# Self-attention keys loaded from within the projections, and the wait for the second queries' stores moved

**Profiler page.** One profiled execution on the slowest core, in us unless ns is written; L12 is line 12 of the kernel. 1 busy time (PEld: TensorE's weight loads), 2 busy tenths in 40 slices (PEclk: granted clock), 3 DMA queues, 4 the chain that ended last, 5 costly groups with the idle time before them and its releaser, 6 DMA issues. The chain is left out here.

```text
span 809.5 us, 11908 instructions; the slowest of 8 cores (793.2 to 809.5 us)
## 1 busy us (share of the span) xinstructions
PE 755.5 (93%) x4592; PEld 512.4 (63%) x4592; DVE 448.4 (55%) x656; ACT 383.7 (47%) x718; POOL 409.6 (51%) x234
## 2 busy tenths in 40 slices
PE   7999998999999999998999998899799999998994
PEld 4888886854444444345889796656665666654783
DVE  2345442687887878755444322654477676315653
ACT  4423422026666666675644421354424666664651
POOL 4311011426988778862445374556233667783540
PEclk9999999999999999999999999999999999999998
DMA  7997789541234421302645055552799173002620
GB/s 194 258 270 208 188 231 238 133 93 34 65 88 93 94 66 28 104 2 75 200 141 171 22 200 115 149 154 48 160 209 200 36 173 105 2 1 67 202 84 28
DMA packets 55545, 99.75 MB, mean 123 GB/s; under 512 B 5430, under 2 KB 30902, under 8 KB 52406
## 3 DMA queue, kind: packets, MB, share of 16 engines
q1 hardware_dynamic: 55484, 98.95, 47.4%
HBM read 76.45 MB, written 22.28 MB: 122 GB/s over the span
## 5 line engine op out<-in xcount | busy, mean ns | idle before, releaser
L1166 POOL TENSOR_TENSOR attn_pair<-attn_prob 128x768 f32<-128x768 f32 (+1 forms) x95 | 193.3, 2042 | 108.3 <-ACT attn_prob L1556 90.2
L1556 ACT ACTIVATE attn_prob<-attn_ps_t 128x384 f32<-128x384 f32 (+1 forms) x384 | 181.6, 525 | 106.6 <-PE attn_ps_t L1381 102.8
L1644 DVE TENSOR_REDUCE attn_mx<-sums 128x1 f32<-128x1024 f32 x132 | 157.9, 1216 | 54.5 <-PE sums L1329 53.7
L1381 PEld LDWEIGHTS attn_ps_t<-attn_early_q_st,attn_early_k_st 99*128 99x128 f32 x512 | 79.5, 188 | 95.6 <-ACT attn_prob L1556 79.8
L1381 PE MATMUL attn_ps_t<-attn_early_q_st,attn_early_k_st 99*128 99x384 f32 (+1 forms) x512 | 135.8, 356 | 3.5 <-ACT attn_prob L1556 2.8
L1329 PE MATMUL sums<-attn_early_k_st,attn_early_q_st 96*128 96x512 f32 x264 | 83.2, 404 | 1.5 <-DVE attn_mx L1644 1.4
L2132 DVE TENSOR_TENSOR ff_h_lo<-ff_h,ff_h_hi 128x384 fp32r<-128x384 f32 (+1 forms) x32 | 35.5, 1110 | 54.7 <-ACT ff_h L2106 54.7
L2154 POOL TENSOR_TENSOR ff_w_lo<-feed_attn,ff_w_hi 128x1024 fp32r<-128x1024 f32 x16 | 41.7, 2612 | 42.6 <-ACT ff_w_hi L2092 39.3
L860 DVE SCALAR_TENSOR_TENSOR ctx_t_lo<-ctx_ps_y,columns,ctx_t_hi 128x512 fp32r<-128x512 f32 (+1 forms) x36 | 26.3, 736 | 65.6 <-ACT ctx_t_hi L821 65.6
L821 ACT ACTIVATE ctx_t_hi<-ctx_ps_y,columns 128x512 fp32r<-128x512 f32 (+1 forms) x36 | 24.4, 679 | 71.6 <-DMA k_lo<-ctx_t_lo 35.1
L290 POOL MEMSET attn_early_k_st<- 3x4096 f32 (+1 forms) x4 | 17.5, 4366 | 77.8 <-DVE ctx_t_lo L860 72.0
(11 more groups left out here) (288 smaller groups left out, 1519.6 us busy)
## 6 DMA issues: line engine op xcount, KB each, us to landing
attn_early_k_st<-k_hi SPq DMA_DIRECT2D x64, 256.0 KB, 7.6
k_hi<-ctx_t_hi SPq DMA_DIRECT2D x32, 256.0 KB, 5.6
k_lo<-ctx_t_lo SPq DMA_DIRECT2D x32, 256.0 KB, 10.1
attn_early_k_st<-k_lo SPq DMA_DIRECT2D x32, 256.0 KB, 7.6
feed_attn<-in_L_xattn_W SPq DMA_DIRECT2D x16, 512.0 KB, 7.5
feed_attn<-in_L_xattn_w SPq DMA_DIRECT2D x16, 512.0 KB, 4.4
piece_stage<-in_ctx SPq DMA_DIRECT2D x8, 512.0 KB, 4.9
ctx_x<-in_ctx SPq DMA_DIRECT2D x3, 1024.0 KB, 10.0
```

What stands on the lines that cost most here:

```text
L1166: ops.tensor_tensor(pair[:, pair_slot(n), :], prob[:, slot_of(u, 2 * p), :], prob[:, slot_of(u, 2 * p + 1), :], ALU.add).then_inc(done, 1)
L1381: mm = nc.tensor.matmul(to, k_slot(slot)[0:ROWS, g, k * P:(k + 1) * P], q_st[0:ROWS, slot, g * queries:(g + 1) * queries], start=True, sto ...
L1556: nc.scalar.activation(prob[:, slot_of(u, k), j * BANK:(j + 1) * BANK], ps_t[:, j, 0:BANK], ACT.Exp, scale=SCALE).then_inc(exp_done, 1)
L1644: nc.vector.reduce_max(mx[:, u % 2, n:n + 1], tile, AX.X).then_inc(s_done, 1)
```

**Timings so far.**

- median of 3 runs: 812.04 us
- profiled execution, its own time: 811.48 us
- span of the slowest core (core 7) in the profile: 809.5 us
- spans of the 8 cores: 793.2 to 809.5 us
- busy in the span: PE, DVE, POOL, ACT: 93%, 55%, 51%, 47%
- loads of self-attention keys, first one issued: 493.18 us
- SyncE's wait at the end of `query2`, for the store q_lo<-query_t_lo: 2.7 us
- PE's waits in 470 to 600 us for the self attention's keys: 4.1 us in 2 waits (longest 2.8 us)

**Computes.**

```python
def _xattn_layer0(x, ctx):                       # no mask
    q, k, v = x @ Wq + bq, ctx @ Wk + bk, ctx @ Wv + bv
    x = x + softmax(q k^T / sqrt(32)) v @ Wo + bo
    return x + gelu(x @ W1 + b1) @ W2 + b2

def _layer1(x, memory, mask):
    x = layernorm(x + mha(x, x, sa_qw, sa_kw, sa_vw, sa_ow, mask), g1, be1)      # self attention
    x = layernorm(x + mha(x, memory, ca_qw, ca_kw, ca_vw, ca_ow), g2, be2)       # cross attention
    return layernorm(x + relu(x @ w1 + b1) @ w2 + b2, g3, be3)
```

**Patch.**

`self_attend` makes the `KeySlots` of the self attention ahead of the projections and gives them to `project`. There SyncE, once it has issued the stores of q and k and all weights are split, waits for the stores of groups 0 and 1 of q and k and issues the loads of the keys of units 0 and 1; this is while TensorE works on the values. The attention block loads only the queries of these units, and queries and keys of units 2 and 3 as before. The semaphores of these slots that only the attention uses are still made there (`keys_alone`, `set_semaphores`). For the block `query2`, the stores of the three groups count on one lasting semaphore; the block no longer waits for it, and `load_queries` in the cross attention waits for all of them (96) instead.

```diff
--- before.py
+++ after.py
@@ -231,7 +231,7 @@
 
     SLOTS = 3
 
-    def __init__(self, nc, tag, parts, heads, top, queries, downwards=False, sem=None, together=False):
+    def __init__(self, nc, tag, parts, heads, top, queries, downwards=False, sem=None, together=False, keys_alone=False):
         self.nc, self.parts, self.heads = nc, parts, heads
         self.size = 4 * heads * parts[0].shape[1]
         self.bottom = top - self.SLOTS * self.size
@@ -247,10 +247,16 @@
         self.query_bottom = self.bottom - 4 * self.SLOTS * columns
         self.queries, self.direct = queries, False
         self.q_st = nc.alloc_sbuf_tensor_at(f"{tag}_q_st", [P, self.SLOTS, columns], F32R, offset=self.query_bottom) if self.outside else None
+        if not keys_alone:
+            self.set_semaphores(sem)
+        self.weights_loaded = sem("weights_loaded") if self.outside else None
+        self.tile_at = self.query_bottom - 64
+        self.stored = [sem("q_stored")] if self.outside and heads == 4 else []
+
+    def set_semaphores(self, sem):
+
         self.q_loaded = [sem(f"q_loaded{s}") for s in range(self.SLOTS)]
         self.minus_done = sem("minus_done")
-        self.weights_loaded = sem("weights_loaded") if self.outside else None
-        self.tile_at = self.query_bottom - 64
 
     def at(self, slot):
 
@@ -280,6 +286,8 @@
 
         rows = slice(u * self.heads * HD, (u + 1) * self.heads * HD)
         self.queries_begun = u + 1
+        if self.direct:
+            sp.wait_ge(self.stored[0], 32 * self.SLOTS)
         for part, at in ((parts[0], 0), (parts[0], 1), (parts[1], 2)):
             sp.dma_start(q_st[at * HD:(at + 1) * HD, u % self.SLOTS, :].bitcast(F32).rearrange("d (g q) -> d g q", g=self.heads),
                          part[rows, :].rearrange("(g d) q -> d g q", d=HD)).then_inc(self.q_loaded[u % self.SLOTS], 16)
@@ -470,7 +478,7 @@
         sp.dma_start(self.at(i), self.weights[i].rearrange("(k p) n -> p k n", p=P)).then_inc(self.loaded[i], 16)
 
 
-def project(nc, const, tag, chunks, width, mats, mask=None, turned=False, row_loads=(), side=None, fill=(), early=None, direct=None, stock=None):
+def project(nc, const, tag, chunks, width, mats, mask=None, turned=False, row_loads=(), side=None, fill=(), early=None, direct=None, stock=None, first_keys=None):
 
 
 
@@ -565,7 +573,7 @@
         wiped = core.sem("wiped")
         tile_ready = core.sem("tile_ready")
         tile_done = core.sem("tile_done")
-        t_stored = [core.sem(f"t_stored{s}") for s in range(KEPT)]
+        t_stored = direct.stored * KEPT if direct else [core.sem(f"t_stored{s}") for s in range(KEPT)]
         mask_tiles = MaskTiles(nc, core, mask, const) if mask is not None else None
         early_b_row = mask_tiles.m_in[:, 0, 0:D].bitcast(F32) if early else None
         block = stack.enter_context(nc.Block())
@@ -666,10 +674,16 @@
                     sp.wait_ge(t_stored[m * early.heads * HD // P], keys_done * 32)
                     early.load(sp, m)
                     early.load_queries(sp, m, mats[3].outputs, early.q_st)
+            if first_keys:
+                assert nc.sbuf_base <= first_keys.bottom and N == 3 and is_t[1]
+                sp.wait_ge(w_done, KT * len(staged))
+                for u in range(2):
+                    sp.wait_ge(t_stored[u], 2 * 32)
+                    first_keys.load(sp, u)
             if side:
                 side.sync(sp, fill["turned"])
                 side.sync(sp, fill["end"], hold=True)
-            for g in range(1 if direct else 0, KEPT):
+            for g in range(0 if direct else KEPT):
                 wait_from(sp, t_stored[g], ts_before(N) * 32)
             for loaded in rows_loaded:
                 sp.wait_ge(loaded, 16)
@@ -1033,9 +1047,14 @@
         early_units = keys.begun if keys else 0
         if keys:
             assert keys.bottom == nc.sbuf_top and keys.SLOTS == SLOTS
-            core.sems += [sem for sems in keys.loaded for sem in sems] + keys.q_loaded + [keys.minus_done]
-            q_memory = core.sbuf("query_memory", [P, SLOTS, COLS], F32R, side="right")
-            assert nc.sbuf_top == keys.query_bottom
+            if not keys.outside:
+                keys.set_semaphores(core.sem)
+            core.sems += [sem for sems in keys.loaded for sem in dict.fromkeys(sems)]
+            if keys.outside:
+                core.sems += keys.q_loaded + [keys.minus_done, *keys.stored]
+            if keys.outside:
+                core.sbuf("query_memory", [P, SLOTS, COLS], F32R, side="right")
+                assert nc.sbuf_top == keys.query_bottom
             if AHEAD:
                 core.sbuf("early_maxima", [P, 16], side="right")
                 assert nc.sbuf_top == keys.tile_at
@@ -2296,16 +2315,18 @@
         def self_attend(S, width, side=None, keys=None, stock=None):
 
             tag = f"_{S}"
+            first_keys = KeySlots(nc, "attn1_early", [k[:, 0:S] for k in k1], 4, nc.sbuf_top, OWN, downwards=True,
+                                  sem=lambda name: lasting(nc, f"attn1_early_{name}"), together=True, keys_alone=True) if side else None
             with ExitStack() as shared:
                 v1 = shared.enter_context(nc.sbuf_tensor(f"v1{tag}", [P, S // P, D], F32)) if side else values
                 project(nc, const, f"self{tag}", [row_tiles[s // P:(s + width) // P] for s in range(0, S, width)], width, [
                     Matrix("T", t["sa_qw"], t["sa_qb"], OWN, q1, live=const["live"][:]), Matrix("T", t["sa_kw"], t["sa_kb"], S, k1),
-                    Matrix("V", t["sa_vw"], t["sa_vb"], S, v1)], side=side, fill={"turned": 2, "end": 2}, stock=stock)
+                    Matrix("V", t["sa_vw"], t["sa_vb"], S, v1)], side=side, fill={"turned": 2, "end": 2}, stock=stock, first_keys=first_keys)
                 wq = tuple(shared.enter_context(nc.sbuf_tensor(f"wq{part}{tag}", [P, KT, D], F32R)) for part in ("hi", "lo")) if side else None
                 with joined(f"1{tag}"):
                     vectors = NormVectors(nc, shared, f"close{tag}", t["g1"], t["be1"])
                     attention(nc, const, f"attn1{tag}", [k[:, 0:S] for k in k1], q1, v1, OWN, t["sa_ow"], t["sa_ob"],
-                              own, masked=True, ahead=(t["ca_qw"], *wq) if side else None, probs=4, pairs=2 if side else 3, side=side,
+                              own, masked=True, keys=first_keys, ahead=(t["ca_qw"], *wq) if side else None, probs=4, pairs=2 if side else 3, side=side,
                               fill={"start": 2, "tiles": [1, 0, 1, 0], "steps": [0, 0, 1, 0, 1, 0, 0, 0, 0, 0, 0, 0], "end": 0}, vectors=vectors, after=ACT.Sqrt)
                     close_attention(nc, const, f"close{tag}", own, OWN_TILES, vectors, side=side, fill=(1, 0), keys=keys)
                 project(nc, const, f"query2{tag}", [row_tiles[:OWN_TILES]], OWN, [
```

**Outcome.** Run time went down by 1.0%.

Over 12 runs each, the changed kernel takes 805.31 us (median) and the kernel before 813.74 us; the ratio is 0.990, with a 95% interval of 0.9876 to 0.9924, that is 6 to 10 us less. The prediction was 805.4 us (range 801.5 to 810.5).

The account below looks back on a forecast made before the run. The prediction took TensorE, busy for 93% of the span, as the bound, standing still at block boundaries for transfers. Terms -2.7 - 1.5 - 1.6 - 0.8 = -6.6 us took 812.0 to 805.4 us, range 801.5 to 810.5.

Parts of the forecast that it names:

- The wait for the keys: Start of self attention: TensorE's 2.75 us wait for keys before the first scores goes, as keys land during the values' projection: -2.7 us.
- The clock lost by that wait: Self attention, side product behind the first scores: with no gap it runs at full clock, about 3.2 instead of 4.8 us: -1.5 us.
- The wait for the stores: End of second queries: block ends with VectorE at 581.74, TensorE starts near 582.2 instead of 583.8: -1.6 us.
- The rival: Earlier loads and SyncE's new wait push back piece loads or queries 1; TensorE waits, loses clock later; time near 814 us.
- The clock behind it: Start of cross attention, after the shortened gap: full clock gains first tiles and product up to 1.7 us, half counted: -0.8 us.
- the reason given for counting only half: Cross attention's first tiles and product: the maxima on VectorE set part of the pace, so -0.8 of up to 1.7 us.
- reading the sum from the slowest core alone: Whole kernel: the terms' sum of -6.6 us is carried to the end, since all blocks stand in series.

**Why the prediction was right, and what it left out.**

The time fell by 1.0% (0.990, interval 0.9876 to 0.9924; 805.31 us against 813.74). The prediction said 805.4 us from a base of 812.0, 0.8% less, and its four terms came from the rows of the slowest core, core 7. The main cause of the outcome is that the keys of units 0 and 1 are already in place when the self attention begins: with this part of the change alone the ratio was 0.9947 (0.9904 to 0.999), the mean span of a core fell by 3.4 us, and on every core the first scores came 6.6 to 6.7 us after the block's first matmul, where the kernel before needed 6.7 to 9.8 us. The moved wait for the stores has a share almost as large: with it alone the mean span of a core fell by 2.3 to 2.9 us (intervals within 1.5 to 4.0), while its ratio for the slowest core, 1.002 (0.978 to 1.026), could not resolve it. Core 7 itself gained 6.3 us from the self attention's first matmul to the cross attention's second pass (119.2 to 112.9), close to the sum of 6.6 that was predicted for it.

- **The wait for the keys, said to be worth 2.7 us.** On core 7 the first scores come 3.1 us earlier within the block, and the row that carried the wait has none left. With the loads of the same keys put back as mere traffic, beside keys that were there early, the first scores still came after 6.6 to 6.7 us on four cores, so it was the keys that were waited for, and the queries alone are in time.
- **The clock lost by that wait, said to be worth 1.5 us.** Core 7 needed 12.8 us from the first scores to the second pass before and 11.3 us after, at a granted clock of 0.59 (partly at 1.2 GHz) and of 1.00 in the stretch behind the first scores. This is 1.5 us, as forecast. Before, only cores 2 and 7 paid it, which stood 2.8 us; core 0 stood 2.6 us and paid nothing. With only the wait for the stores moved, one core paid it after 2.4 us and one after 2.5 us, so the length of the standstill alone does not decide. With 12 more filling matmuls put into the kernel before, in place of the standstill, the stretch was 11.2 to 11.3 us on four cores, at up to 88% DMA share against 94% in the slow stretch before, so contention of that size slows nothing; on three of the four the keys may have been in time anyway, so this supports the clock as the cause more than it proves it. The Trainium skill, "TensorE: Matmul & The Clock Gate", Part 1, names two states of this clock, 1.2 and 2.4 GHz, and says that how busy TensorE has recently been sets them. The trace agrees on the levels: the matmuls of the side product started 0.43 us apart in the slow stretch and 0.23 us apart in the same place after the change.
- **The wait for the stores, said to be worth 1.6 us.** The gap on core 7 went from 2.8 to 1.05 us, 1.7 us, and is 1.0 to 1.1 us on every core with only this wait moved too; VectorE's last eviction ends the block, 0.3 us ahead of TensorE's start. The rival, that the moved wait would push back later loads and TensorE with them, did not come: SyncE waits 1.2 us or less for these stores now, and TensorE for no queries.
- **The clock behind it, said to be worth 0.8 us.** The size came out, 0.9 us on core 7 (27.3 to 26.4 us to the cross attention's second pass), but partly by luck, and the reason given for counting only half did not hold. All of it was gained at the start: the window there went from 0.72 to 1.00, and after 20 us core 7 was 1.6 us ahead. Then the clock fell in a place where it had stayed at 1.00 before (0.53 over 3 us), and 0.8 us was lost again. The maxima on VectorE took nothing of the gain up to there. Why the clock fell at the later place is open. On cores 4, 5 and 6 this stretch became 1.6 to 3.9 us shorter.
- **What was given back.** On core 7 0.9 us, which was not forecast: the wait for the keys of the last unit, which are still loaded only when a slot is free, grew from 1.36 to 2.23 us. Over all eight cores this wait was 1.3 us on average before and after, so it is the spread between cores and no cost of the change.
- **The step that failed: reading the sum from the slowest core alone.** The prediction treated the piece loads (they feed the side products) only as something that might be pushed back. In the kernel before they already stood behind 1.15 MB of keys (two units of three 192 KB loads): on core 5 they took 13.9 and 13.6 us to land, ScalarE waited for them ahead of its exponentials, TensorE stood 4.1 us, and the next 6 us ran at a clock of 0.51. Core 4, whose wait for a piece was only 1.1 us, was late mostly for other reasons: 1.5 us ahead of its first scores, 2.2 us for the last unit's keys, and a clock of 0.50 over the first 6 us of the cross attention, behind a gap of 2.5 us. These two cores needed 122.7 and 121.8 us for the stretch in which core 7 needed 119.2, and took 11.0 and 10.9 us less after the change. So more than one kind of stall stood behind the maximum over the cores, and the change removed those at the first scores, behind the pieces and at the stores: over the eight cores the stretch took 111.6 to 122.7 us before and 110.9 to 113.0 after. With the same key loads put back as mere traffic, the piece stall came back on one core (4.3 us of standstill, 54.4 us from the self attention's second pass to its end, where the changed kernel needs 47.0 to 48.3). Cores 4 and 5 had entered the self attention 4.1 and 6.6 us ahead of core 7 in this execution, so the total shows 8 us and not 11.

The total of 8.4 us between the medians is 1.8 us more than the 6.6 forecast, and the forecast lies within the interval. That the spread between the cores became smaller fits the excess, but how much of it this is, and how much the spread of the runs, is open.

**What to carry to other kernels.**

A load that opens a stage can cost more than its wait: here it cost two of eight cores 1.5 us of TensorE's clock behind it, and the loads issued behind it took up to 13.9 us to land instead of 4.8, for which another engine waited several steps later. In a program on several cores read the waits of all cores for the stage, not of the slowest one alone, because different stalls can take turns in setting the end, and compare mean spans of the cores as well as the maximum. After a standstill is removed, look whether the clock falls at a later place instead. Where a block ends on a store whose data only a later load needs, wait in front of that load, and see what ends the block then.

**What the runs showed of the hardware.**

Whose first keys come late follows an order that is strictest within the pairs of cores 0 and 1, 2 and 3, 4 and 5, 6 and 7. In the kernel before and in both runs with only the wait for the stores moved, in all 12 pairs the core that reached the self attention's block later (counted from its own first instruction) was the one whose first scores came later: 9.7 against 6.7 us, 9.8 against 6.8, 8.5 against 6.7 and 9.8 against 7.3 before. Between cores of different pairs the same order held in 51 of 72 cases. The late pieces fell on either core of a pair: on the earlier one in core 5 before (4.1 us of standstill) and core 0 with only the wait for the stores moved (3.4 us), on the later one in core 4 with the key loads put back as traffic (4.3 us). The Trainium skill, "HBM Reference", Specifications (TRN2), says that the two cores of a pair share the bandwidth of their memory domain. The order within the pairs agrees with that, but no run here moved one core of a pair against the other, so the sharing is argued and not shown.
